# Rounding normalised rows on GpSimd and laying out their transposed halves with ScalarE, in the tokenising and quantised-attention stage of a vision tower

## The chip, the cores and the metric

One core of one Trainium2 chip. The metric is the device time of one execution in microseconds; three runs of the kernel before gave 2012.23, 2013.91 and 2017.13, and their median, 2013.91 us, is the time before.

## What is computed

64 images are cut into 196 patches each and projected to 192 channels; with a class token that makes 197 rows an image. A layer norm, an attention with 12 heads and a mixture of experts follow. What matters here is the step between the layer norm and the attention's first product:

```python
def _layernorm(x, axis=-1, eps=1e-05):
    m = jnp.mean(x, axis=axis, keepdims=True)
    v = jnp.var(x, axis=axis, keepdims=True)
    return (x - m) / jnp.sqrt(v + eps)

def fake_quant(x, n_bits=8):
    qmax = 2 ** (n_bits - 1) - 1
    scale = jnp.maximum(jnp.max(jnp.abs(x)) / qmax, 1e-08)
    q = jnp.clip(jnp.round(x / scale), -qmax - 1, qmax) * scale
    return x + jax.lax.stop_gradient(q - x)

qkv = jnp.einsum('bnc,oc->bno', fake_quant(x), fake_quant(w_qkv)) + b_qkv
```

The rows are normalised, divided by one scale over all of them, and rounded to integers; then query, key and value are products over the 192 channels, and the largest absolute value of each of the three is needed for the next quantisation.

## The kernel before

The kernel runs in stages, each closed by a barrier of all engines: `embed` (patches to rows), `normalise` (the stage that is changed), `attend_maxima`, `attend`, and the expert stages. `normalise` begins with a chain of small VectorE operations (scales, integer weights), then enters a loop, and ends with another short chain.

The rows lie in `p.h` as 98 columns of 128 rows by 192 channels: 64 images by two patch rows, for each of 14 patch columns and 7 pairs of patch rows. The loop takes two columns in a **turn**, so there are 49 turns; seven turns make a **group** (two patch rows of all images). In a turn

- ScalarE writes y = h x rstd + t0 into `y[:, t % 2]`, two instructions of 128x192 (L491);
- TensorE transposes y in fp32: for each of the two columns the first 128 channels (L528) and the last 64 (L529), all into the PSUM bank `pa[t % 2]`;
- VectorE rounds by adding and subtracting MAGIC (12582912.0, 1.5 x 2^23) while it moves both halves from PSUM to the bf16 arrays `x0` (128 channels) and `x1` (64 channels), one instruction for each half (L652), called **spreads** here. An image has 197 places in `x0`, and a turn fills four of them for each of the 64 images, so the output goes out in runs of four bf16 elements.

Once a group's seven turns are in `x0` and `x1`, the products for its columns can run. There are ten **channel pairs** a group (`channels(g, d)`): four matmuls each (L541 over 128 channels, L542 over the other 67 rows, twice), into two of the first four banks of `pq`, alternately banks 0, 1 and 2, 3. After each pair VectorE takes the largest absolute value of both banks (`maxima`, L660), and the pair after next may then use them (semaphore `q_max`).

The order is written out by hand on each engine. TensorE in pass t: the transpositions of turn t + 1, then those pairs of the group before that the list CUTS gives to the pass: 1, 1, 2, 1, 2, 1, 2. VectorE in pass t: the spreads of turn t, then the same pass's maxima. ScalarE runs through the turns, two buffers ahead at most (it waits for `t_done`). A turn's transpositions wait for y and for the spreads of turn t - 2. After the 49 turns the ten pairs of the last group and their maxima stand alone. GpSimd only sets a few rows to 1.0 at the start of the stage.

Of the kernel before, what the change touches and what calls it, by code (L numbers as in the profile page):

```python
# [19 lines left out]
F32 = mybir.dt.float32  # L20
# [4 lines left out]
ALU = mybir.AluOpType  # L25
# [5 lines left out]
D = 192  # L31
SIDE = HW // PATCH
# [6 lines left out]
NG = SIDE // 2  # L39
ROWS = 2 * B  # L40
# [6 lines left out]
MAGIC = 12582912.0  # L47
D1 = D - 128
# [31 lines left out]
def need(eng, sem, value):  # L80

    if isinstance(value, int) and value <= 0:
        return
    eng.wait_ge(sem, value)


def need_apart(eng, sem, value, tick):


    need(eng, sem, value)  # L90
    if not isinstance(value, int):
        eng.sem_inc(tick, 1)
# [110 lines left out]
def turn_maxima(nc, p, bank, values, n, sem):  # L203

    nc.tensor.transpose(bank[0:n, 0:128], values, p.idf[:]).then_inc(sem, 1)


def spread_maxima(nc, p, bank, n, sem):

    nc.tensor.matmul(bank[:, 128:128 + n], p.ones3[0:n, :], p.diag[0:n, 0:n], start=True, stop=True).then_inc(sem, 1)  # L210
# [213 lines left out]
def normalise(p):  # L424

    nc, I = p.nc, p.ins
    NT = NG * SIDE
    with ExitStack() as c:
# [10 lines left out]
        bres = p.sb("bias_rest", [1, 3 * D], F32, c)  # L439
        bpart = p.sb("bias_parts", [1, 3, 3 * D], BF16, c)  # L440
        y = p.sb("y", [ROWS, 2, 2, D], F32, c)
        cy = p.sb("class_y", [128, D], F32, c)
        cq = p.sb("class_q", [128, D], BF16, c)
        pm = p.sb("partition_max", [128, 3], F32, c)
        mx = p.sb("qkv_max", [128, NG, 5, PAIRS], F32, c)
        pa = [p.ps(f"pa{k}", [128, 4, 128], F32, c) for k in range(2)]
        pq = p.ps("pq", [128, 5, 512], F32, c)
        bank = p.ps("maxima", [128, 512], F32, c)
        (ld, chain, chain_a, red, w_t, w_ok, b_in, b_mv, y_ready, t_done, x_ready, cls_t,
         q_done, q_max, red2, eps_ok, max_ok, rows_ok, ones_ok, tick_t) = p.sems(  # L450
            p.early, "b", "ld chain chain_a red w_t w_ok b_in b_mv y_ready t_done x_ready cls_t "
            "q_done q_max red2 eps_ok max_ok rows_ok ones_ok tick_t")
        DOUBLES = ([((q, j), (q, j + 1)) for q in range(PAIRS) for j in (0, 2)]
                   + [((q, 4), (q + 1, 4)) for q in range(0, PAIRS, 2)])
        ND = len(DOUBLES)
        CUTS = [ND * w // (SIDE // 2) for w in range(SIDE // 2 + 1)]

        def chunk(j):
            return min(128, 3 * D - j * 128)

        def columns(g):
            return (1 + 2 * SIDE * g, 2 * SIDE) if g else (0, 2 * SIDE + 1)
        x0, x1 = p.x0, p.x1
        cw1 = p.cw1
        p.cw0 = cw0
        with nc.Block() as block:
            @block.sync
# [12 lines left out]
            @block.scalar  # L480
            def _(act):
                act.wait_ge(eps_ok, 1)
                act.activation(t1[:], p.mv[:, :, 1], ACT.Sqrt, bias=p.col(C_EPS, 0, ROWS)).then_inc(chain_a, 1)
                act.activation(cst[:, 10:11], cst[:, 7:8], ACT.Sqrt, bias=p.col(C_EPS)).then_inc(chain_a, 1)
                act.wait_ge(rows_ok, 1)

                for t in range(NG * SIDE // 2):
                    need(act, t_done, t - 1)
                    for u in range(2):
                        at = 2 * t + u  # L490
                        ins = act.activation(y[:, t % 2, u, :], p.h[:, at, :], ACT.Identity, scale=rstd[:, at:at + 1],  # L491
                                             bias=t0[:, at:at + 1])
                    ins.then_inc(y_ready, 1)

            @block.gpsimd
            def _(pool):
                pool.memset(x1[D1:KB], 1.0).then_inc(ones_ok, 1)
                pool.wait_ge(ones_ok, 1)

            @block.tensor  # L500
            def _(pe):

                pe.wait_ge(max_ok, 1)
                turn_maxima(nc, p, bank, pm[:], 3, red)
                pe.wait_ge(max_ok, 2)
                spread_maxima(nc, p, bank, 3, red)
                pe.wait_ge(w_ok, 1)
                pw = pq[:].bitcast(BF16)
                for t in range(5):
                    rows = 128 if t < 4 else 64  # L510
                    nc.tensor.transpose(pw[:, 0, t * 128:t * 128 + rows], wq[0:rows, t, 0:128], p.idb[0:rows, 0:rows])
                    nc.tensor.transpose(pw[0:D1, 1, t * 128:t * 128 + rows], wq[0:rows, t, 128:D], p.idb[0:rows, 0:rows])
                for t in range(2):
                    rows = 128 if t < 1 else 64
                    nc.tensor.transpose(pw[:, 2, t * 128:t * 128 + rows], wq[0:rows, 5 + t, 0:128], p.idb[0:rows, 0:rows])
                    last = nc.tensor.transpose(pw[0:D1, 3, t * 128:t * 128 + rows], wq[0:rows, 5 + t, 128:D],
                                               p.idb[0:rows, 0:rows])
                pe.wait_ge(cls_t, 1)
                nc.tensor.transpose(pw[:, 4, 0:2], cq[0:2, 0:128], p.idb[0:2, 0:2])
                last = nc.tensor.transpose(pw[0:D1, 4, 128:130], cq[0:2, 128:D], p.idb[0:2, 0:2])  # L520
                last.then_inc(w_t, 1)

                def turn(t):
                    b = t % 2
                    pe.wait_ge(y_ready, t + 1)
                    need(pe, x_ready, t - 1)
                    for u in range(2):
                        nc.tensor.transpose(pa[b][:, u, 0:ROWS], y[:, b, u, 0:128], p.idf[0:ROWS, 0:ROWS])  # L528
                        done = nc.tensor.transpose(pa[b][0:D1, 2 + u, 0:ROWS], y[:, b, u, 128:D], p.idf[0:ROWS, 0:ROWS])  # L529
                    done.then_inc(t_done, 1)  # L530

                def channels(g, d):
                    if d == 0:
                        need_apart(pe, x_ready, 7 * (g + 1), tick_t)
                    need_apart(pe, q_max, ND * g + d - 1, tick_t)
                    first, n = columns(g)
                    for k, (q, j) in enumerate(DOUBLES[d]):
                        m = slice(j * 128, j * 128 + chunk(j))
                        o = pq[0:chunk(j), 2 * (d % 2) + k, 0:PB * n].rearrange("p (b x) -> p b x", b=PB)
                        images = slice(PB * q, PB * (q + 1))  # L540
                        nc.tensor.matmul(o, cw0[:, m], x0[:, images, first:first + n], start=True, stop=False)  # L541
                        last = nc.tensor.matmul(o, cw1[:, m], x1[:, images, first:first + n], start=False, stop=True)  # L542
                    last.then_inc(q_done, 1)

                turn(0)
                pe.wait_ge(w_ok, 2)
                pe.wait_ge(ones_ok, 1)
                for g in range(NG):
                    for w2 in range(SIDE // 2):
                        t = g * (SIDE // 2) + w2  # L550
                        if t + 1 < NG * SIDE // 2:
                            turn(t + 1)
                        if g:
                            for d in range(CUTS[w2], CUTS[w2 + 1]):
                                channels(g - 1, d)
                for d in range(ND):
                    channels(NG - 1, d)
                pe.wait_ge(max_ok, 3)
                turn_maxima(nc, p, bank, pm[:], 3, red2)
                pe.wait_ge(max_ok, 4)  # L560
                spread_maxima(nc, p, bank, 3, red2)

            @block.vector
            def _(dve):
# [78 lines left out]

                dve.sem_inc(w_ok, 1)

                def spread(g, w2):
                    t = g * (SIDE // 2) + w2
                    b = t % 2
                    dve.wait_ge(t_done, t + 1)
                    for dst, src, rows in ((x0, pa[b][:, 0:2, :], 128), (x1, pa[b][0:D1, 2:4, :], D1)):  # L650
                        first = 1 + 2 * SIDE * g + 4 * w2
                        ins = dve.tensor_scalar(dst[0:rows, :, first:first + 4].rearrange("p b (u e) -> p b u e", e=2),  # L652
                                                src.rearrange("p u (b e) -> p b u e", e=2), MAGIC, MAGIC, ALU.add, ALU.subtract)
                    ins.then_inc(x_ready, 1)

                def maxima(g, d):
                    dve.wait_ge(q_done, ND * g + d + 1)
# [4 lines left out]

                for g in range(NG):
                    for w2 in range(SIDE // 2):
                        spread(g, w2)
                        if g:
                            for d in range(CUTS[w2], CUTS[w2 + 1]):
                                maxima(g - 1, d)
# [1812 lines left out]
```

## Time and profile before

| | |
|---|---|
| median of three runs | 2013.91 us |
| profiled execution | 2015.43 us, span 2013.5 us |
| busy over the span | PE 74%, VectorE 71%, ScalarE 68%, GpSimd 54% |
| `normalise`, first to last instruction | about 285 to 430 us of the span |
| its loop of turns and channel pairs | about 311 to 422 us |

In the rows below PE is TensorE's matmuls, PEld its weight loads, DVE VectorE, ACT ScalarE, POOL GpSimd. Times are microseconds from the start of the span unless ns is written. Tile names are those of the program's buffers without their numbers: `xq_t` is x0 and x1, `pa` the transpositions, `qkv_max` the maxima, `x_transposed` and `tp` those of the stage before. A line of a timeline can hold several instructions of one kind (x2); its length is then from the first's start to the last's end, and instructions of one engine overlap a little. The bracket at the end is the idle time in front and what ended it.

### The profile page before, as it was taken

The numbers are of one execution on the slowest core, as the hardware profiler recorded it, in microseconds if no ns is written. First come the engines' busy times: TensorE is split into PE (matmuls) and PEld (weight loads), VectorE is DVE, ScalarE is ACT, GpSimd is POOL, SyncE is SP. The second block draws the span as 40 slices with busy tenths as digits, with TensorE's granted clock in tenths as the row PEclk, the third lists the DMA queues.
The fourth block names the chain that finished last, engine by engine and source line by source line (L and its number), as shares of the span: only waits on it lengthen the run. The fifth ranks groups of instructions, "written<-read, shape, count | busy, mean of one in ns | idle before, by whom it ended". The sixth has DMA issues, their size and how long they took to land. (4 is left out here: it accounts for less than half of the span.)

```text
span 2013.5 us, 49200 instructions
## 1 busy us (share of the span) xinstructions
PE 1491.8 (74%) x12152; PEld 986.3 (49%) x12153; DVE 1425.9 (71%) x3598; ACT 1361.4 (68%) x3957; POOL 1095.7 (54%) x1852
## 2 busy tenths in 40 slices
PE   6999957856656565664488885888882999995664
PEld 5999954421111111111244443445441988885563
DVE  2554559977777777786466666788886777675798
ACT  1333324419999999999599995777662776665675
POOL 2333330036666666664355553477775788887454
PEclk9999988965555555555555555555555999998887
DMA  7664410002222222221544543544533555554995
GB/s 297 251 244 175 183 40 1 1 25 81 87 76 85 76 75 76 79 93 55 120 137 137 149 147 116 167 154 152 153 131 111 138 139 142 139 147 115 296 288 155
DMA packets 184973, 263.31 MB, mean 131 GB/s; under 512 B 28372, under 2 KB 147363, under 8 KB 180328
## 3 DMA queue, kind: packets, MB, share of 16 engines
q1 hardware_dynamic: 137456, 202.16, 32.1%
q0 software_dynamic: 19840, 39.17, 5.5%
q10 hardware_dynamic: 27540, 20.52, 3.3%
q8 instruction: 41, 0.67, 0.1%
q14 instruction: 96, 0.79, 0.1%
HBM read 149.17 MB, written 108.01 MB: 128 GB/s over the span
## 5 line engine op out<-in xcount | busy, mean ns | idle before, releaser
L956 ACT ACTIVATE exps_summed<-s,neg_shift 128x197 f32<-128x197 f32 x1184 | 481.9, 535 | 32.1 <-POOL neg_shift L830 30.1
L956 ACT ACTIVATION_READ_ACCUMULATOR exps_summed<-s,neg_shift (+1 forms) x1184 | 339.2, 317 | 0.0
L993 DVE TENSOR_REDUCE score_max<-s 128x788 f32 (+3 forms) x320 | 285.9, 893 | 66.5 <-PE s L900 58.8
L1353 ACT ACTIVATE exps<-st,scalars 128x788 f32<-128x788 f32 (+1 forms) x320 | 246.4, 892 | 17.1 <-PE st L1262 17.1
L2034 POOL DMA_INDIRECT expert_sums<-y_tile,row_places x216 | 218.2, 1010 | 60.5 <-issue 28.6
L384 PE MATMUL mm<-w_tok,x_transposed 128*128 128x192 f32 x1176 | 209.4, 329 | 0.8 <-ACT x_transposed L345 0.8
L345 ACT COPY x_transposed<-tp 128x768 f32<-128x768 f32 x98 | 78.1, 798 | 176.8 <-PE tp L376 176.8
L384 PEld LDWEIGHTS mm<-w_tok,x_transposed 128*128 128x128 f32 x1176 | 190.8, 192 | 1.2 <-ACT x_transposed L345 1.2
L1173 POOL TENSOR_SCALAR probs<-exps 128x788 bf16<-128x788 f32 (+1 forms) x160 | 130.0, 819 | 101.9 <-ACT exps L1353 101.8
L367 POOL TENSOR_SCALAR x_patches<-x_tile 128x768 f32<-128x768 f32 x98 | 81.5, 832 | 187.8 <-PE tp L376 172.1
L900 PE MATMUL s<-k_int,qk_int 16*128 16x197 bf16 x768 | 98.7, 354 | 108.8 <-ACT exps_summed L956 106.0
L1173 DVE TENSOR_SCALAR probs<-exps 128x788 bf16<-128x788 f32 (+1 forms) x160 | 94.0, 588 | 107.8 <-ACT exps L1353 75.0
L830 POOL TENSOR_TENSOR neg_shift<-score_max,neg_alpha 128x4 f32<-128x4 f32 (+1 forms) x320 | 63.7, 199 | 147.3 <-DVE score_max L993 128.1
L1577 POOL DMA_INDIRECT listed_rows<-z_rows_a,row_index x99 | 103.7, 1047 | 63.3 <-DVE row_index L1759 33.8
L2127 ACT ACTIVATE g<-dn,down_bias 128x256 f32<-128x256 f32 x216 | 90.5, 470 | 68.7 <-PE dn L2076 64.2
L978 DVE TENSOR_SCALAR qkv_y<-pqk,scalars 128x394 f32<-128x394 f32 (+1 forms) x192 | 116.8, 609 | 16.8 <-POOL v_slots L818 13.0
L409 DVE TENSOR_TENSOR h_rows_all<-mm,posb 128x192 f32<-128x192 f32 x98 | 35.1, 358 | 130.3 <-PE mm L384 130.3
L908 PE MATMUL s<-k_int,qk_int 16*64 16x197 bf16 x768 | 59.7, 369 | 88.6 <-ACT exps_summed L956 87.9
L769 POOL TENSOR_SCALAR qk_int<-qkv_y,scalars 128x394 bf16<-128x394 f32 x96 | 122.2, 1273 | 1.2 <-DVE qkv_y L978 0.7
L900 PEld LDWEIGHTS s<-k_int,qk_int 16*128 16x128 bf16 x768 | 26.2, 106 | 196.6 <-ACT exps_summed L956 179.4
L1577 POOL DMA_INDIRECT listed_rows<-z_rows_b,row_index x99 | 100.1, 1011 | 30.2 <-issue 27.1
L1262 PE MATMUL st<-q_shifted,k_ones 32*128 32x197 bf16 x768 | 79.6, 352 | 41.8 <-ACT exps L1353 27.7
(413 smaller groups left out, 4432.8 us busy)
## 6 DMA issues: line engine op xcount, KB each, us to landing
x_tile<-in_x SPq DMA_DIRECT2D x21, 1792.0 KB, 10.9
z_tile<-listed_rows SPq DMA_DIRECT2D x108, 196.0 KB
v_ints<-v_slots SPq DMA_DIRECT2D x32, 480.0 KB
v_slots_in<-v_ints SPq DMA_DIRECT2D x32, 480.0 KB, 3.7
q_ints<-qk_int SPq DMA_DIRECT2D x32, 295.5 KB
k_ints<-k_int SPq DMA_DIRECT2D x32, 295.5 KB
q_shifted<-q_ints SPq DMA_DIRECT2D x32, 295.5 KB, 3.6
k_ones<-k_ints SPq DMA_DIRECT2D x32, 295.5 KB, 4.5
```

Of the source, the lines that this page charges most:

```text
L367: pool.tensor_scalar(xs[:, w % 2, :].rearrange("p (f w) -> p f w", w=PATCH), src, 1.0, 0.0, ALU.mult, ALU.add).then_inc(xs_ready, 1)
L384: last = nc.tensor.matmul(mm[t % 2][:, 0:D], xt[:, t % 2, k * ROWS:(k + 1) * ROWS], w_tok[:, k, :], start=(k == 0), stop=(k == KCH - 1))
L769: pool.tensor_scalar(qk[:, s, g], y[:, g % 2], p.col(C_MQ), None, ALU.subtract).then_inc(used, 1)
L900: ins = nc.tensor.matmul(o[:, 2 * b + m, 0:SEQ], qk[lo:lo + HD, s, g, m * SEQ:m * SEQ + 128], kk[lo:lo + HD, s, g, m * SEQ:(m + 1) * SEQ], ...
L956: act.activation(gone[:, w % 2, k], ps[(turn + w) % 3][:, k, 0:SEQ], ACT.Exp, scale=alpha, bias=nb[:, s, to:to + 1], accum_out=p.lsum[:, b ...
L978: dve.tensor_scalar(y[:, f % 2, 0:w], pqk[:, f % 2, 0:w], p.col(C_CQK if f < GRP else C_CV), p.col(C_MQ), ALU.mult, ALU.add).then_inc(y_re ...
L993: dve.tensor_reduce(columns(m, u), src, op=ALU.max, axis=AXL.X).then_inc(max_done, 1)
L1173: eng.tensor_scalar(pr[:, s, at(u):at(u) + size(u), 0:SEQ], ex[:, v % 4, 0:size(u)], 1.0, 128.0, ALU.mult, ALU.add).then_inc(sem, 1)
L1353: act.activation(ex[:, v % 4, 0:size(u)], src, ACT.Exp, scale=alpha, bias=p.col(C_LNSA)).then_inc(e_ready, 1)
L1577: pool.indirect_dma_start(p.zs[:, :], bass.IndirectOffsetOnAxis(ap=idx[0:rows, s, 4 * a + t:4 * a + t + 1], axis=0), z[0:rows, s, t, :], N ...
L2034: pool.indirect_dma_start(p.yD[:, :], bass.IndirectOffsetOnAxis(ap=to[:, k, t:t + 1].bitcast(U32), axis=0), y[:, k, t, :], None, bounds_ch ...
L2127: act.activation(g[:, k % 2, m], pd[k % 2][:, m], ACT.Gelu, scale=1.0 / WSCALE, bias=p.db[:, bass.ds(e * 2 + m, 1)]).then_inc(gs, 1)
```

## The change

GpSimd rounds a turn's rows before they are transposed: it adds MAGIC and then -MAGIC to the 128x384 values of `y[:, t % 2]` and writes fp32 to a new buffer `yr`. TensorE transposes `yr`, still in fp32. The first 128 channels go to `pa[t % 2]` as before; the last 64 go to another bank: the bank of the maxima (`bank`) in even turns and the fifth bank of `pq` in odd turns. What was a spread becomes a plain copy: ScalarE copies the first 128 channels of every turn, and the last 64 of the even turns, behind the y of two turns later; VectorE copies the last 64 channels of the odd turns (24 of 49), where the spreads of the turn stood. Semaphore `x_ready` is split into `x0_act`, `x1_act` and `x1_dve`; `r_ready` comes from GpSimd. ScalarE's y now waits for the rounding two turns back instead of the transpositions, and GpSimd waits for those.

```diff
+        yr = p.sb("y_rounded", [ROWS, 2, 2, D], F32, c)
...
+        def turned_to(x, rows, t):
+            first = 1 + 4 * t
+            return x[0:rows, :, first:first + 4].rearrange("p b (u e) -> p b u e", e=2)
+        def first_channels(t):
+            return pa[t % 2][:, 0:2, :]
+        def last_channels(t):
+            b = pq[:, 4] if t % 2 else bank[:]
+            return b[0:D1, 0:2 * ROWS].rearrange("p (u n) -> p u n", u=2)
+        def by_image(v):
+            return v.rearrange("p u (b e) -> p b u e", e=2)
...
-                for t in range(NG * SIDE // 2):
-                    need(act, t_done, t - 1)
+                def copies(t):
+                    act.wait_ge(t_done, t + 1)
+                    act.copy(turned_to(x0, 128, t), by_image(first_channels(t))).then_inc(x0_act, 1)
+                    if t % 2 == 0:
+                        act.copy(turned_to(x1, D1, t), by_image(last_channels(t))).then_inc(x1_act, 1)
+                for t in range(TURNS):
+                    need(act, r_ready, t - 1)
...
                     ins.then_inc(y_ready, 1)
+                    if t >= 2:
+                        copies(t - 2)
+                copies(TURNS - 2)
+                copies(TURNS - 1)
...
+                for t in range(TURNS):
+                    pool.wait_ge(y_ready, t + 1)
+                    need(pool, t_done, t - 1)
+                    pool.tensor_scalar(yr[:, t % 2], y[:, t % 2], MAGIC, -MAGIC, ALU.add, ALU.add).then_inc(r_ready, 1)
...
                 def turn(t):
-                    pe.wait_ge(y_ready, t + 1)
-                    need(pe, x_ready, t - 1)
+                    pe.wait_ge(r_ready, t + 1)
+                    need(pe, x0_act, t - 1)
+                    need(pe, x1_dve if t % 2 else x1_act, t // 2)
                     for u in range(2):
-                        nc.tensor.transpose(pa[b][:, u, 0:ROWS], y[:, b, u, 0:128], p.idf[0:ROWS, 0:ROWS])
-                        done = nc.tensor.transpose(pa[b][0:D1, 2 + u, 0:ROWS], y[:, b, u, 128:D], p.idf[0:ROWS, 0:ROWS])
+                        nc.tensor.transpose(first_channels(t)[:, u], yr[:, b, u, 0:128], p.idf[0:ROWS, 0:ROWS])
+                        done = nc.tensor.transpose(last_channels(t)[:, u], yr[:, b, u, 128:D], p.idf[0:ROWS, 0:ROWS])
...
-                        need_apart(pe, x_ready, 7 * (g + 1), tick_t)
-                    need_apart(pe, q_max, ND * g + d - 1, tick_t)
+                        turns = (SIDE // 2) * (g + 1)
+                        pe.wait_ge(x0_act, turns)
+                        pe.wait_ge(x1_act, (turns + 1) // 2)
+                        pe.wait_ge(x1_dve, turns // 2)
+                    need(pe, q_max, ND * g + d - 1)
...
-                def spread(g, w2):
-                    t = g * (SIDE // 2) + w2
-                    b = t % 2
+                def odd_turn(t):
                     dve.wait_ge(t_done, t + 1)
-                    for dst, src, rows in ((x0, pa[b][:, 0:2, :], 128), (x1, pa[b][0:D1, 2:4, :], D1)):
-                        first = 1 + 2 * SIDE * g + 4 * w2
-                        ins = dve.tensor_scalar(dst[0:rows, :, first:first + 4].rearrange("p b (u e) -> p b u e", e=2),
-                                                src.rearrange("p u (b e) -> p b u e", e=2), MAGIC, MAGIC, ALU.add, ALU.subtract)
-                    ins.then_inc(x_ready, 1)
+                    dve.tensor_copy(turned_to(x1, D1, t), by_image(last_channels(t))).then_inc(x1_dve, 1)
...
-                        spread(g, w2)
+                        t = g * (SIDE // 2) + w2
+                        if t % 2:
+                            odd_turn(t)
```

## Rows read from the trace of the kernel before

**Rows 1.** Busy time by stretch (us; in brackets instructions), granted clock, DMA share, GB/s.

```profile
311.30:321.00 9.70, 8.94 (x42) 5.68 (x43) 6.97 (x17) 7.68 (x17) 0.00 (x0) 0.66 0.01 2
...
336.00:351.00 15.00, 12.45 (x68) 6.56 (x68) 14.94 (x25) 6.89 (x14) 0.00 (x0) 1.00 0.00 1
...
408.00:422.00 14.00, 11.55 (x44) 3.78 (x41) 12.67 (x13) 0.00 (x0) 0.00 (x0) 0.88 0.00 0
```

**Rows 2.** Groups by line and shape, VectorE: count, busy us, mean ns, idle before.

```profile
L660 DVE TENSOR_REDUCE qkv_max<-pq 128x2 f32<-128x896 f32 x48 | 50.6, 1077 | 1.2 <-PE pq L542 1.1
...
L652 DVE TENSOR_SCALAR xq_t<-pa 128x256 bf16<-128x256 f32 x49 | 22.4, 458 | 1.8 <-PE pa L529 1.3
L652 DVE TENSOR_SCALAR xq_t<-pa 64x256 bf16<-64x256 f32 x49 | 21.5, 438 | 0.0
```

**Rows 3.** Timeline of VectorE, 335 to 350 us: start, length, line, count, idle before.

```profile
335.13 0.79 DVE L652 TENSOR_SCALAR xq_t<-pa 128x256 bf16<-128x256 f32 x2
...
339.25 2.07 DVE L660 TENSOR_REDUCE qkv_max<-pq 128x2 f32<-128x896 f32 x2
341.23 0.79 DVE L652 TENSOR_SCALAR xq_t<-pa 128x256 bf16<-128x256 f32 x2
341.93 1.06 DVE L660 TENSOR_REDUCE qkv_max<-pq 128x2 f32<-128x896 f32 x1
...
350.18 0.79 DVE L652 TENSOR_SCALAR xq_t<-pa 128x256 bf16<-128x256 f32 x2
```

**Rows 4.** Timeline of TensorE, 342 to 343 us.

```profile
342.17 0.30 PE L528 MATMUL pa<-ident_f,y 128*128 128x128 f32 x1 [0.81 <-DVE xq_t L652]
...
342.63 0.36 PE L541 MATMUL pq<-xq_t,w_qkv 128*128 128x448 bf16 x1
...
343.44 0.36 PE L541 MATMUL pq<-xq_t,w_qkv 128*128 128x448 bf16 x1
```

**Rows 5.** Timeline of ScalarE, 317 to 342 us.

```profile
316.93 3.69 ACT L491 ACTIVATE y<-h_rows_all,row_tmp,rstd 128x192 f32<-128x192 f32 x8 [0.25 <-PE pa L529]
...
340.48 0.98 ACT L491 ACTIVATE y<-h_rows_all,row_tmp,rstd 128x192 f32<-128x192 f32 x2 [1.08 <-PE pa L529]
```

**Rows 6.** Groups by line and shape, ScalarE, other stages.

```profile
L345 ACT COPY x_transposed<-tp 128x768 f32<-128x768 f32 x98 | 78.1, 798 | 176.8 <-PE tp L376 176.8
...
L2134 ACT COPY y_tile<-up 128x384 f32<-128x384 f32 x108 | 51.7, 478 | 7.8 <-DMA expert_sums<-y_tile,row_places 6.5
```

**Rows 7.** Groups by line and shape, VectorE, a later stage.

```profile
L2160 DVE TENSOR_TENSOR z_lo<-zt,z_hi 128x256 f16<-128x256 f32 x108 | 45.4, 420 | 26.9 <-ACT z_hi L2120 26.6
```

**Rows 8.** Groups by line and shape, GpSimd.

```profile
L769 POOL TENSOR_SCALAR qk_int<-qkv_y,scalars 128x394 bf16<-128x394 f32 x96 | 122.2, 1273 | 1.2 <-DVE qkv_y L978 0.7
...
L367 POOL TENSOR_SCALAR x_patches<-x_tile 128x768 f32<-128x768 f32 x98 | 81.5, 832 | 187.8 <-PE tp L376 172.1 <-DMA x_tile<-in_x 15.7
...
L793 POOL TENSOR_SCALAR v_slots<-qkv_y 128x192 bf16<-128x192 f32 x64 | 21.4, 350 | 3.9 <-issue 2.8 <-DVE qkv_y L978 0.2
```

**Rows 9.** Timeline, 408 to 422 us.

```profile
408.22 2.06 DVE L660 TENSOR_REDUCE qkv_max<-pq 64x2 f32<-64x896 f32 x2
...
410.33 0.55 PE L541 MATMUL pq<-xq_t,w_qkv 128*128 128x448 bf16 x1
...
412.04 1.09 DVE L660 TENSOR_REDUCE qkv_max<-pq 128x2 f32<-128x896 f32 x1 [0.41 <-PE pq L542]
...
413.53 8.61 DVE L660 TENSOR_REDUCE qkv_max<-pq 128x2 f32<-128x896 f32 x8 [0.40 <-PE pq L542]
...
414.68 0.38 PE L541 MATMUL pq<-xq_t,w_qkv 128*128 128x448 bf16 x1 [0.30 <-DVE qkv_max L660]
```

**Rows 10.** Timeline, opening of the loop.

```profile
311.39 0.47 PE L528 MATMUL pa<-ident_f,y 128*128 128x128 f32 x1 [3.71 <-DVEq L644]
...
319.41 0.37 PE L541 MATMUL pq<-xq_t,w_qkv 128*128 128x464 bf16 x1
...
320.45 1.13 DVE L660 TENSOR_REDUCE qkv_max<-pq 128x2 f32<-128x928 f32 x1 [0.98 <-PE pq L542]
```

More of the change, by code:

```diff
@@ L448, in normalise @@
         bank = p.ps("maxima", [128, 512], F32, c)
[L449 to L452, printed above, removed]
+        (ld, chain, chain_a, red, w_t, w_ok, b_in, b_mv, y_ready, r_ready, t_done, x0_act, x1_act, x1_dve, cls_t,
+         q_done, q_max, red2, eps_ok, max_ok, rows_ok, ones_ok) = p.sems(
+            p.early, "b", "ld chain chain_a red w_t w_ok b_in b_mv y_ready r_ready t_done x0_act x1_act x1_dve cls_t "
+            "q_done q_max red2 eps_ok max_ok rows_ok ones_ok")
         DOUBLES = ([((q, j), (q, j + 1)) for q in range(PAIRS) for j in (0, 2)]
@@ L464, in normalise @@
         cw1 = p.cw1
+        TURNS = NG * SIDE // 2
+        def turned_to(x, rows, t):
[8 more added lines that the diff above has]
+            return v.rearrange("p u (b e) -> p b u e", e=2)
         p.cw0 = cw0
```

## The prediction

> **What bounds the kernel now.** First the busy table by stretch [rows 1], because the page's shares (PE 74%, VectorE 71% over the whole span) mix stages with different limits. The edited loop runs from 311 to 422 us, and there VectorE is busy 14.95 of every 15.00 us. TensorE has 12.4, ScalarE 6.9 (46%), GpSimd none. So here the bound is VectorE and nothing else, and a gain can be no larger than what this 111 us stage gives.
>
> Next the groups by line [rows 2]: VectorE runs two things only, 98 spreads (49 at 0.458, 49 at 0.438 us) and 70 maxima (about 1.08 us). Then VectorE's timeline [rows 3], since instructions overlap and the pace matters more than the duration: a spread pair shows 0.79 us but the maximum behind it starts 0.70 after it, so one spread costs 0.35; two maxima take 1.98 up to the next spread, so one costs 1.00. A group of seven turns takes 350.18 - 335.13 = 15.05 us, and 14 x 0.35 + 10 x 1.00 = 14.9 explains it. TensorE [rows 4] is next in line: a turn's four transpositions take 0.44 us (0.46 in the row, which stands behind a wait), a channel pair 0.81 (342.63 to 343.44), so a group needs 7 x 0.44 + 10 x 0.81 = 11.2. The margin under VectorE is therefore large before the change and thin after it.
>
> The profiled execution took 2015.43 us, 1.5 above the median of 2013.91. I make the sum against the former and subtract 1.5 at the end.
>
> **The change part by part.**
>
> Removed from VectorE: 98 spreads. Added: 24 copies of 64x256 (call one an odd copy). I price one at the 0.35 of a spread, its nearest row [rows 2, 3]: same tile, same scattered output, same 256 elements. VectorE's own work for two groups, now seven odd copies and twenty maxima, is 7 x 0.35 + 20 x 1.00 = 22.45, or 11.2 a group. If nothing else bound, that would be the result. The Trainium skill (VectorE: DVE Perf Modes, the perf-mode tier table) lets a copy out of PSUM reach at most twice the plain rate; the spreads here, tensor_scalar from PSUM, show no sign of it. By that rule the 21 odd copies among the maxima could give back up to half of 21 x 0.35, an estimate of 3.7 us more gain; I leave it out.
>
> Added to ScalarE: 49 copies of 128x256 and 25 of 64x256. The trace has no such copy, but it has others out of PSUM [rows 6]: 0.478 at 384 elements and 0.798 at 768, 0.833 ns an element, which gives 0.371 at 256. y's rows take 0.98 for two and 3.69 for eight, so one behind another costs 0.45 and overlaps its forerunner by 0.08 of its 0.53; a copy behind another then costs 0.29 [rows 5]. A turn is then 2 x 0.45 + 1.5 x 0.29 = 1.34 to 2 x 0.49 + 1.5 x 0.37 = 1.54 us, a group 9.4 to 10.8. The unknown is the output in runs of four bf16 elements, which ScalarE writes nowhere before. VectorE pays hardly anything for it: 0.458 against 0.420 for a contiguous 128x256 [rows 2, 7]. Lower bound 0.37, upper bound 0.80, the longest plain copy out of PSUM in [rows 6]; I take 0.37, as the sister engine's row is nearest.
>
> Added to GpSimd: 49 additions over 128x384. Two-immediate operations took 0.832 at 768 elements and 0.350 at 192 [rows 8], 0.84 ns an element, so 0.51; upper bound 1.27, the slow 128x394 form with a column operand. It sits between y and the transposition: transposed (turn t), rounding of t+2, transposed (t+2) is 0.64 + 0.05 + 0.51 + 0.11 = 1.3 us, and 2.1 at the upper bound, against two turns, some 3.6 us. Work of two turns on TensorE and VectorE covers it; so it costs nothing in the groups and at most 0.8 in the opening.
>
> Changed for TensorE: the same four fp32 transpositions, into other banks. What changes is whom a turn waits for. Turn t+2 needs the halves of turn t laid out. ScalarE does its copies about a turn after the transposition, in time. For an odd turn VectorE's copy is needed, and it stands in VectorE's queue behind the maxima of the pass before. Before the change the same wait is there, 0.81 us long in front of the turn at 342.17 [rows 4], but VectorE was never idle for it.
>
> So I walk two groups pass by pass. Ingredients: channel pair 0.81 on TensorE, its maximum ready 1.00 after its start (last of four matmuls at 0.60, 0.36 long, 0.03 to VectorE); a pair waits for the maximum two before and starts 1.15 after that one's start [rows 9]: 413.53 to 414.68. An odd copy ends 0.09 after the next maximum's start (0.44 long, started 0.35 ahead); TensorE follows 0.15 later (342.02 to 342.17 [rows 3, 4]), transposes for 0.44, and the next maximum is ready 1.00 after that: 0.09 + 0.15 + 0.44 + 1.00 = 1.68. Where the pass with the odd copy has one maximum, VectorE is through in 1.00 and idles 0.68; where it has two, 2.00 covers it. With the fixed cuts (passes of 1, 1, 2, 1, 2, 1, 2 maxima) and the odd turns in passes 0, 2, 4, 6 of one group and 1, 3, 5 of the next, a single maximum follows an odd copy four times in two groups: 4 x 0.68. The two-bank exchange itself (a maximum, its pair, the maximum two on: 2.15 for two) costs 0.15 at three other places. Two groups take 22.45 + 2.72 + 0.45 = 25.6 us against 30.1.
>
> Groups: before, the first maximum starts at 320.45 [rows 10] and the sixtieth ends at 410.28 (408.22 + 2.06 [rows 9]), 89.8 us. After: three times 25.62, less the first odd copy of 0.35, plus the 0.06 by which a maximum's duration passes its pace, 76.6. Gain 13.3. Bounds: without the 0.68 waits it is 3 x 22.9, gain 21.4; with copies of 0.80 ScalarE paces it at 0.90 + 1.5 x 0.72 = 1.98 a turn, 13.8 a group, gain 7.5.
>
> Opening: before, turns 1 to 8 are spaced by VectorE, and the first pair starts at 319.41 [rows 10]. After, ScalarE spaces them. Turn 1 still waits for the weights and starts at 311.39, done 312.5. Until the halves of turn 6 stand, ScalarE does nine copies and five pairs of y: 9 x 0.29 + 5 x 0.90 = 7.1 to 9 x 0.37 + 5 x 0.98 = 8.2, so to 320.1 in the middle; turn 8 (0.1 + 0.44, or twice 0.44 at the 1.2 GHz level) and 1.00 (1.71 at that level, 410.33 to 412.04 [rows 9]) give a first maximum at 321.6 to 322.8, against 320.45. I take 2.0 lost. Bounds 0.6 and 5.4 (8.2 on ScalarE, the lower clock, and two more passes under it at twice 1.25).
>
> Tail: the last ten maxima end at 422.14, 11.86 after the sixtieth, though the exchange alone needs 10.8; the granted clock there is 0.88, and the pair at 410.33 runs at the lower level [rows 1, 9]. After, TensorE comes to the tail denser. I take 0.7 gained, bounds 0 and 1.1.
>
> Sum: -13.3 + 2.0 - 0.7 = -12.0. From 2015.43 that is 2003.4; against the median, 2001.9.
>
> **The rivals.** *The odd copies do not hold TensorE up.* If the waits of 0.68 vanish, gain 21.4 - 2.0 + 0.7 = 20, time 1994. For it: the copies might be faster. Against: VectorE's queue order is fixed, and the wait is in the trace already.
>
> *ScalarE becomes the bound*, because scattered bf16 writes are slow on it. At 0.80 a copy the groups gain 7.5, the opening loses 9 x 0.43 = 3.9 more: net 2.3, time 2011.6. From about 0.85 a copy on, the kernel is slower. Nothing in the rows speaks for it except that the form is missing.
>
> *TensorE loses its clock.* The granted clock was 0.66 in the opening, where TensorE begins with turns alone, 1.00 in the groups, 0.88 in the tail [rows 1], so part of the opening and of the tail ran at the lower of the two levels (1.2 GHz). After the change the opening is sparser (0.88 us of work per 1.5), so the channel pairs may begin at 1.2 GHz. A group there costs TensorE at most twice 11.2, or 22.4, instead of 12.8. It decides after a little over one group: 12 / 9.6; held through all six it would be 46 slower, 2060. Against: with pairs TensorE works 11.2 of 12.8 us, denser than the 11.2 of 15.05 that ran at 1.00. The Trainium skill (TensorE: Matmul & The Clock Gate, Part 1) says that the throttled state is the default and activity releases it; the rows agree: 1.00 where TensorE is busy 12.4 of 15.
>
> **How the numbers follow.** A difference under about 0.3% (6 us; the three runs shown spread over 4.9) can't be told from none. Forecast, gain 8 to 16: 0.60, all of it faster. No hold-up: 0.15, faster. ScalarE the bound: 0.15, split 0.04 faster, 0.08 same, 0.03 slower. Clock: 0.10, split 0.02, 0.04, 0.04. Faster 0.81, same 0.12, slower 0.07. The range is 1994, the first rival, to 2009, the dear bounds of opening and copies together; above it lie most of the last two rivals, 0.17, below it 0.03.
>
> **What would show it.** VectorE's period of two groups near 25.6 with idle of about 0.7 before four maxima; ScalarE's copies at 0.37; GpSimd's additions near 0.5; the first maximum near 322; busy share of VectorE in the groups near 0.88 and of ScalarE some 0.8. The prediction is wrong if ScalarE's copies take over 0.6, if TensorE waits for ScalarE rather than VectorE in the groups, or if the clock is under 1.00 after 330.

## The result and the profile after

The changed kernel takes 2009.58 us (median of 17 runs, 2005.78 to 2012.48); the kernel before, on the same chip, 2014.23 us. The ratio is 0.9978, with a 95% interval of 0.9970 to 0.9985. That is 4.65 us or 0.22% less. The interval lies wholly under 1, so the kernel is faster, but by less than the 0.3% (6 us) that the prediction asked for before it calls two times different; 12.0 us less was forecast, and 2009.58 is just above the range's upper end of 2009. The profiled execution of after took 2012.48 us, its span is 2010.7.

The stretches, in the columns of [rows 1]:

```profile
311.30:321.00 9.70, 7.14 (x28) 4.54 (x28) 1.58 (x4) 7.95 (x20) 8.13 (x6) 0.50 0.01 2
321.00:336.00 15.00, 14.65 (x70) 7.79 (x68) 10.59 (x13) 12.03 (x30) 12.33 (x9) 0.81 0.00 0
336.00:351.00 15.00, 13.66 (x78) 7.36 (x76) 12.78 (x15) 10.66 (x27) 11.04 (x9) 1.00 0.00 1
...
396.00:408.00 12.00, 11.00 (x50) 4.01 (x47) 11.23 (x13) 1.25 (x3) 0.00 (x0) 1.00 0.00 0
```

In the groups VectorE fell from 14.94 of 15 us to 12.78 [rows 1], as the change intends. But GpSimd, idle before, is now busy 8.13 of the opening's 9.7 us and 11.04 of 15 in the groups. The opening runs wholly at a granted clock of 0.50 where it had 0.66, and the low clock reaches on into 321 to 336. The groups by line and shape, 305 to 414 us, say why (columns as in [rows 2]; 47 of the 49 roundings fall into this window):

```profile
L529 POOL TENSOR_SCALAR y_rounded<-y 128x384 f32<-128x384 f32 x47 | 69.8, 1497 | 22.8 <-PE pq L561 12.5 <-PE maxima L561 9.8
...
L506 ACT CAST xq_t<-pa 128x256 bf16<-128x256 f32 x49 | 23.1, 471 | 27.7 <-PE maxima L561 13.6 <-PE pq L561 13.6
...
L508 ACT CAST xq_t<-maxima 64x256 bf16<-64x256 f32 x25 | 11.6, 463 | 0.0
...
L683 DVE CAST xq_t<-pq 64x256 bf16<-64x256 f32 x24 | 10.9, 456 | 8.6 <-PE pq L561 8.6
```

A rounding takes 1.497 us, three times the 0.51 forecast and more than the upper bound of 1.27. ScalarE's copies take 0.47 and 0.46 instead of 0.37; the odd copy, 0.456, is a spread's price.

The opening on GpSimd's timeline:

```profile
308.04 1.50 POOL L529 TENSOR_SCALAR y_rounded<-y 128x384 f32<-128x384 f32 x1 [4.78 <-PE maxima L561]
312.87 11.75 POOL L529 TENSOR_SCALAR y_rounded<-y 128x384 f32<-128x384 f32 x8 [3.33 <-PE pq L561]
```

and on TensorE's:

```profile
318.81 0.48 PE L560 MATMUL pa<-ident_f,y_rounded 128*128 128x128 f32 x1 [0.35 <-POOL y_rounded L529]
...
320.29 0.47 PE L560 MATMUL pa<-ident_f,y_rounded 128*128 128x128 f32 x1 [0.36 <-POOL y_rounded L529]
...
321.75 0.47 PE L560 MATMUL pa<-ident_f,y_rounded 128*128 128x128 f32 x1 [0.35 <-POOL y_rounded L529]
...
322.66 0.59 PE L576 MATMUL pq<-xq_t,w_qkv 128*128 128x464 bf16 x1
...
326.61 0.38 PE L560 MATMUL pa<-ident_f,y_rounded 128*128 128x128 f32 x1
```

Eight roundings run without a gap, 1.46 us apart, and each turn of TensorE waits for one. The first channel pair starts at 322.66 against 319.41 [rows 10], with matmuls of 0.59 us, the length at the lower clock (0.37 in [rows 10]); only at 326.61 are they short again.

VectorE's timeline over two groups and in the tail:

```profile
321.44 0.46 DVE L683 CAST xq_t<-pq 64x256 bf16<-64x256 f32 x1 [2.48 <-PE pq L561]
324.45 1.13 DVE L689 TENSOR_REDUCE qkv_max<-pq 128x2 f32<-128x928 f32 x1 [2.54 <-PE pq L577]
...
338.72 0.45 DVE L683 CAST xq_t<-pq 64x256 bf16<-64x256 f32 x1
339.07 1.06 DVE L689 TENSOR_REDUCE qkv_max<-pq 128x2 f32<-128x896 f32 x1
340.80 2.09 DVE L689 TENSOR_REDUCE qkv_max<-pq 128x2 f32<-128x896 f32 x2 [0.66 <-PE pq L577]
...
354.51 3.23 DVE L689 TENSOR_REDUCE qkv_max<-pq 128x2 f32<-128x896 f32 x3
357.66 0.46 DVE L683 CAST xq_t<-pq 64x256 bf16<-64x256 f32 x1
...
363.77 1.09 DVE L689 TENSOR_REDUCE qkv_max<-pq 128x2 f32<-128x896 f32 x1 [0.16 <-PE pq L577]
364.78 0.45 DVE L683 CAST xq_t<-pq 64x256 bf16<-64x256 f32 x1
...
399.34 14.09 DVE L689 TENSOR_REDUCE qkv_max<-pq 128x2 f32<-128x896 f32 x13
```

Two groups take 364.78 - 338.72 = 26.06 us, with the idle of 0.66 behind an odd copy and a single maximum, as walked. The first maximum starts at 324.45, 4.0 later than the 320.45 of [rows 10] (3.8 later if both are counted from the start of turn 1, 311.60 and 311.39); the last ends at 399.34 + 14.09 = 413.43. Before, the loop ended at 413.53 + 8.61 = 422.14 [rows 9]. So the edited loop gains 8.7 us, and half of it is missing from the measured time.

Most of the rest goes in the next stage, `attend_maxima`. It runs over 32 couples of images, and GpSimd marks each by the same operation (`q_ends`). The first and the last of them, before:

```profile
440.30 0.53 POOL L784 TENSOR_TENSOR q_ends<-qk_int,q_rows 128x60 bf16<-128x60 bf16 x2
...
927.26 0.53 POOL L784 TENSOR_TENSOR q_ends<-qk_int,q_rows 128x60 bf16<-128x60 bf16 x2
```

and after:

```profile
430.83 0.54 POOL L815 TENSOR_TENSOR q_ends<-qk_int,q_rows 128x60 bf16<-128x60 bf16 x2
...
921.75 0.54 POOL L815 TENSOR_TENSOR q_ends<-qk_int,q_rows 128x60 bf16<-128x60 bf16 x2
```

From the first to the last it took 927.26 - 440.30 = 486.96 us before and takes 921.75 - 430.83 = 490.92 now, 4.0 more, though no line of this stage changed. Most couples follow each other 15.6 us apart; three take longer, where the stage's hardware loop (six couples an iteration) goes round: 18.4 to 18.6 before, 19.5 to 19.6 after. These three edges make 3.2 of the 4.0. GpSimd's timeline at such an edge, before:

```profile
571.32 0.20 POOL L830 TENSOR_TENSOR neg_shift<-score_max,neg_alpha 128x4 f32<-128x4 f32 x1 [3.29 <-issue]
571.70 0.35 POOL L812 TENSOR_SCALAR v_ends<-qkv_y 128x192 bf16<-128x192 f32 x1 [0.18 <-issue]
572.24 1.00 POOL L818 TENSOR_TENSOR v_slots<-v_ends,end_rows 128x192 bf16<-128x192 bf16 x2 [0.19 <-POOL v_ends L812]
```

and after:

```profile
562.17 0.20 POOL L861 TENSOR_TENSOR neg_shift<-score_max,neg_alpha 128x4 f32<-128x4 f32 x1 [3.39 <-issue]
562.55 0.35 POOL L843 TENSOR_SCALAR v_ends<-qkv_y 128x192 bf16<-128x192 f32 x1 [0.18 <-issue]
564.13 1.00 POOL L849 TENSOR_TENSOR v_slots<-v_ends,end_rows 128x192 bf16<-128x192 bf16 x2 [1.22 <-issue]
```

The stall of 3.3 us in which the engine waits for nothing the profile shows was there already; a second one of 1.22 has joined it two instructions on. The change puts 99 more instructions into GpSimd's program ahead of this loop (49 roundings, their waits, two others), so the same loop stands at another place of it.

The two profiled spans differ by 2.8 us only. Between the edited loop and the first couple the profile after is 0.8 shorter (17.40 for 18.16), but behind the last couple it is 2.7 longer (1088.92 for 1086.20). Nothing was changed there, and in the eleven profiles of this document this last piece takes between 1084.5 and 1089.1 us. That 8.7 less 4.0 comes so near to the 4.65 of the medians is therefore in part luck; the profiles are not that exact.

### The profile page after: what moved, and what is told of

The parts are those of the page before. It is cut to its first block and busy times, and to the rows that moved or that the text cites. A ratio compares the mean times of both kernels' runs of the same rounds, so it can differ in the third digit from the quotient of the medians.

```text
span 2010.7 us, 49305 instructions
## 1 busy us (share of the span) xinstructions
PE 1491.7 (74%) x12152; PEld 988.0 (49%) x12153; DVE 1397.9 (70%) x3524; ACT 1386.5 (69%) x4031; POOL 1173.8 (58%) x1901
## 5 line engine op out<-in xcount | busy, mean ns | idle before, releaser
L367 POOL TENSOR_SCALAR x_patches<-x_tile 128x768 f32<-128x768 f32 x98 | 81.7, 834 | 186.9 <-PE tp L376 171.2
## 6 DMA issues: line engine op xcount, KB each, us to landing
x_tile<-in_x SPq DMA_DIRECT2D x21, 1792.0 KB, 11.2
```

Of the source, the lines that this page charges most:

```text
L367: pool.tensor_scalar(xs[:, w % 2, :].rearrange("p (f w) -> p f w", w=PATCH), src, 1.0, 0.0, ALU.mult, ALU.add).then_inc(xs_ready, 1)
```

## The experiments

Ratios are to the kernel before on the same chip. "Stage" is the time from the first to the last couple of `attend_maxima`.

**The hold-up.** Theory: the odd copy's place behind the maxima holds up TensorE. Rival: two groups take 26 us because ScalarE's copies or GpSimd's roundings pace them. The copy goes one pass earlier in VectorE's queue:

```diff
-                        if t % 2:
-                            odd_turn(t)
+                        if t % 2 == 0 and t + 1 < TURNS:
+                            odd_turn(t + 1)
```

> Only the order on VectorE is changed: the copy of an odd turn stands one pass earlier in its queue, ahead of the maxima of the pass before. Theory (turn t+2 waits for the odd copy, which waits behind maxima; that is the 0.66 us idle in front of a maximum, four times in two groups): the idle goes, two groups take about 23.2 us instead of 26.06, the loop is 8 us shorter and the kernel near 2001. Rival (GpSimd's rounding at 1.50 us a turn, or ScalarE, sets the pace in the groups too): two groups stay at about 26, the time at 2009.6.

2004.13 us, ratio 0.9943 (0.9928 to 0.9957). VectorE's timeline of this kernel:

```profile
340.82 0.46 DVE L683 CAST xq_t<-pq 64x256 bf16<-64x256 f32 x1
...
350.43 1.09 DVE L689 TENSOR_REDUCE qkv_max<-pq 128x2 f32<-128x896 f32 x1 [0.16 <-PE pq L577]
...
360.06 2.08 DVE L689 TENSOR_REDUCE qkv_max<-pq 64x2 f32<-64x896 f32 x2 [0.19 <-PE pq L577]
...
364.61 0.46 DVE L683 CAST xq_t<-pq 64x256 bf16<-64x256 f32 x1
```

The waits of 0.66 are gone, only the exchange's 0.16 and 0.19 are left, and two groups take 364.61 - 340.82 = 23.79. So neither ScalarE nor GpSimd sets 26.06. The gain was put too high, though: the loop ends at 408.51, 4.9 sooner than in the changed kernel and not 8, for the first maximum comes 0.65 later in this profile and TensorE has no idle time left (busy 15.00 of 15.00 us from 336 to 351).

**The rounding's form.** One multiplication by 1.0 and one addition on GpSimd; MAGIC is taken off again by the copies, on ScalarE through a bias:

```diff
-                    pool.tensor_scalar(yr[:, t % 2], y[:, t % 2], MAGIC, -MAGIC, ALU.add, ALU.add).then_inc(r_ready, 1)
+                    pool.tensor_scalar(yr[:, t % 2], y[:, t % 2], 1.0, MAGIC, ALU.mult, ALU.add).then_inc(r_ready, 1)
...
-                    act.copy(turned_to(x0, 128, t), by_image(first_channels(t))).then_inc(x0_act, 1)
+                    act.activation(turned_to(x0, 128, t), by_image(first_channels(t)), ACT.Identity, bias=neg[:]).then_inc(x0_act, 1)
```

> GpSimd does y x 1.0 + MAGIC only (one multiplication by one and one addition, the form of the stage before); the subtraction of MAGIC goes into ScalarE's copies (as a bias) and into the odd copies. Theory (it is the form of two additions that costs GpSimd 1.50 us, and that paces the opening at 1.46 us a turn): GpSimd's rows fall to about 0.51, the first maximum comes at about 322 instead of 324.45, the groups stay at 26.06 for two, the kernel gains about 2.4 us more, near 2007. Rival (fp32 over 384 columns costs GpSimd that much whatever the operations): rows stay near 1.5, ScalarE's copies get 0.1 dearer, time 2009.6 or a little above.

2009.54 us, ratio 0.9970 (0.9960 to 0.9979): no faster than the changed kernel. The groups by line and shape:

```profile
L507 ACT ACTIVATE xq_t<-pa,neg_magic 128x256 bf16<-128x256 f32 x49 | 28.2, 576 | 23.3 <-PE maxima L562 13.7 <-PE pq L562 9.3
L530 POOL TENSOR_SCALAR y_rounded<-y 128x384 f32<-128x384 f32 x47 | 24.1, 512 | 69.0 <-PE pq L562 32.4 <-PE maxima L562 19.5 <-ACT y L515 17.1
```

Same tile, same shape, same engine: 512 ns instead of 1497. The price is that of two additions (with these immediates), not of the fp32 write or the place. But the first maximum comes at 323.48, only 1.0 earlier where 2.4 was expected: with a bias ScalarE's copies take 0.576, and TensorE's turns now wait for them:

```profile
317.86 0.45 PE L561 MATMUL pa<-ident_f,y_rounded 128*128 128x128 f32 x1 [0.52 <-ACT xq_t L509]
319.18 0.47 PE L561 MATMUL pa<-ident_f,y_rounded 128*128 128x128 f32 x1 [0.24 <-POOL y_rounded L530]
320.81 0.45 PE L561 MATMUL pa<-ident_f,y_rounded 128*128 128x128 f32 x1 [0.52 <-ACT xq_t L509]
```

Two turns take 320.81 - 317.86 = 2.95, the pace of the slow rounding again. A rounding of 0.51 with ScalarE's plain copies was not run, so it stays open what the slow rounding alone costs the opening.

**The place of GpSimd's later loop.** The kernel before gets 98 increments more on GpSimd (99 instructions as compiled), in a stage where it idles, and nothing else; the changed kernel gets 28 (29 as compiled), so that the loop stands 128 places further than in the kernel before:

```diff
+                for _ in range(98):
+                    pool.sem_inc(pad, 1)
```

> The kernel before, with 98 increments of an unused semaphore on GpSimd where it stands idle in the stage, so that GpSimd's later instructions lie 99 places later, as the change moves them. Theory (the 3.6 us that the changed kernel gives back after the stage come from where GpSimd's loop lies in its instruction stream): this stage's end doesn't move, but in the next stage three loop edges grow by about 1.15 us each, so the kernel is 3 to 4 us slower than before, near 2017.5. Rival (the give-back is chance of a run or comes from the earlier start): no difference, 2014.2.

> The changed kernel, with 28 such increments behind the last rounding, so that GpSimd's later instructions lie 128 places later than before in all. Theory (placement, with a period of 128 instructions): the three edges fall back to what they were before, the gain of the stage stays whole, 8 us under before, near 2006. Rival (no placement effect, or another period): 2009.6 as the changed kernel, or some other change at the edges.

The first: 2019.61 us, ratio 1.0015 (1.0005 to 1.0026); the edited loop ends at 421.80 as ever, the stage takes 491.93 instead of 486.96, the edges 20.0 to 20.1, and GpSimd's timeline has the second stall in front of another instruction:

```profile
571.53 0.20 POOL L832 TENSOR_TENSOR neg_shift<-score_max,neg_alpha 128x4 f32<-128x4 f32 x1 [3.44 <-issue]
573.38 0.35 POOL L814 TENSOR_SCALAR v_ends<-qkv_y 128x192 bf16<-128x192 f32 x1 [1.65 <-issue]
```

The second: 2005.80, ratio 0.9954 (0.9941 to 0.9968); the edges are back at 18.5 to 18.6 and the stage at 488.28. So more instructions ahead of the loop take the 4 us, without any of the change's work, and still more of them, which put it at another place, give 2.6 of the 4.0 back. The 1.3 that stay are not at the edges: one couple of each iteration takes 15.9 us instead of 15.6.

**The opening.** The first seven turns go the old way (TensorE transposes y, VectorE spreads), GpSimd and ScalarE's copies begin with turn 7; then nine turns (`SIDE // 2 + 2`), so that the hand-over falls behind the first channel pair:

```diff
+        HEAD = SIDE // 2
...
-                for t in range(TURNS):
+                for t in range(HEAD, TURNS):
                     pool.wait_ge(y_ready, t + 1)
...
-                        if t % 2:
+                        if t < HEAD:
+                            spread(t)
+                        elif t % 2:
                             odd_turn(t)
```

> The first seven turns are done the old way (TensorE transposes y itself, VectorE spreads and rounds both halves, GpSimd and ScalarE's copies begin with turn 7). If the loss at the opening comes from GpSimd's 1.50 us rounding pacing the first turns, the first maximum is back at 320.0 to 320.9, the full clock comes as early as before, the two groups' 26.06 stays, and the loop ends near 409.5 to 410: 3.5 to 4 us faster than the changed kernel, ratio to the kernel before near 0.996. Rival: the change's later turns are what counts, the groups begin no earlier than GpSimd lets turns 7 to 13 follow, and the time is that of the changed kernel within 1 us. The three loop edges of the next stage stay near 19.5, as 86 added GpSimd instructions still move its program.

> As the kernel with seven turns done the old way, but nine: the hand-over to GpSimd falls behind the first channel pair. If a rounding of 1.50 us between y and the transposition costs its whole length only where TensorE has no channel pairs to do meanwhile, and the lower clock follows from that gap, then the first maximum is at 320.3 to 320.9 as before the change, the clock doesn't fall back to 0.5 behind 317.3, TensorE's wait in front of turn 9 is under 1 us, and the loop ends near 410 (two more spread turns cost VectorE 1.05). Ratio 0.994 to 0.995. Rival: the wait moves on with the hand-over: TensorE waits some 2 us in front of turn 9, the clock falls, and the second or third maximum comes as late as with seven turns.

Seven turns: 2005.90 us, ratio 0.9951 (0.9937 to 0.9964), but the first maximum comes at 323.92, not at 320.5. TensorE's timeline:

```profile
317.51 0.27 PE L576 MATMUL maxima<-ident_f,y 128*64 128x128 f32 x1
319.75 0.33 PE L575 MATMUL pa<-ident_f,y_rounded 128*128 128x128 f32 x1 [1.97 <-POOL y_rounded L537]
...
321.22 0.47 PE L575 MATMUL pa<-ident_f,y_rounded 128*128 128x128 f32 x1 [0.81 <-POOL y_rounded L537]
...
322.13 0.59 PE L592 MATMUL pq<-xq_t,w_qkv 128*128 128x464 bf16 x1
```

The clock had risen (0.27 at 317.51), then TensorE stood 1.97 us before turn 7, since its rounding lies whole between y and the transposition, and at 321.22 the clock is the lower one again (granted 1.00 in 318 to 320.5 us, 0.50 in 321 to 324). The expectation missed this; so did its rival, since the time did fall. Of that fall the loop gives 1.4 us (its end is 412.03, not 410) and `attend_maxima` 2.0: its edges take 18.5 to 18.8, where 19.5 was expected. So this kernel shows little about the opening. Nine turns: 2004.54, ratio 0.9942 (0.9929 to 0.9954); the wait in front of turn 9 is 1.07 (under 1 was expected), and no matmul behind it is long:

```profile
308.77 0.48 PE L575 MATMUL pa<-ident_f,y 128*128 128x128 f32 x1 [3.70 <-DVEq L695]
...
318.35 0.33 PE L575 MATMUL pa<-ident_f,y_rounded 128*128 128x128 f32 x1 [1.07 <-POOL y_rounded L537]
...
318.84 0.37 PE L592 MATMUL pq<-xq_t,w_qkv 128*128 128x464 bf16 x1
```

In this profiled run the whole loop began early, turn 1 at 308.77 where it is 311.39 before [rows 10], so that its first maximum, 317.32, and its loop end, 406.56, flatter it by some 3 us; the last kernel below, with turn 1 at 311.75, shows 320.30. From turn 1 to the first maximum both take 8.55 us, the kernel before 9.06. Both edits keep GpSimd and ScalarE's copies out of the first turns, so they don't tell the two engines apart; the timeline does, where turns 4 to 8 of the changed kernel wait for the rounding. ScalarE is close behind it there, busy 4.72 of 5.00 us from 316 to 321.

**All together.** First the early copy with GpSimd's program 128 places on; then with seven turns the old way; then with nine.

> The odd copy one pass earlier in VectorE's queue, and 28 semaphore increments behind GpSimd's last rounding, so that its program stands 128 places further than before. If the hold-up of TensorE and the placement of GpSimd's later loop are two separate losses, they add: two groups 23.8, loop end 408.5, loop edges 18.5, and 3.4 us faster than the earlier copy alone (ratio near 0.9925, about 2001). Rival: the placement gain is hidden once the loop ends earlier, or the increments hit something else: no better than 0.9943.

> All three together: first seven turns the old way, odd copies one pass early, 41 increments so that GpSimd's program stands 128 places further than before. If the three losses are separate, first maximum near 320.5, two groups near 23.8, loop end near 404, edges 18.5: about 18 us under the kernel before, ratio 0.991, near 1997. Rival: with the opening repaired something else (ScalarE at 9.4 to 10.8 a group, GpSimd at 1.5 a turn) holds the groups, two groups stay above 24.5 and the ratio above 0.9925.

> Nine turns the old way, odd copies a pass early, GpSimd's program 128 places further than before. If the three losses are separate: first maximum 320.3 to 320.9, two groups 23.8, loop end 404 to 405, loop edges 18.5, some 20 us under the kernel before, ratio 0.990. Rival: the lower clock falls on the first pairs all the same, loop end 407 as with seven turns, ratio 0.9915.

| | time, us | ratio (interval) | first maximum | loop ends | stage |
|---|---|---|---|---|---|
| early copy, place | 2003.64 | 0.9937 (0.9924 to 0.9950) | 325.50 | 409.20 | 488.74 |
| and seven turns | 2000.32 | 0.9917 (0.9901 to 0.9934) | 323.32 | 407.15 | 488.86 |
| and nine turns | 1999.59 | 0.9916 (0.9903 to 0.9929) | 320.30 | 403.97 | 489.42 |

The loop of the last kernel ends 18.2 us sooner than in the kernel before, and 17.0 of them reach the end (2016.56 less 1999.59). Its loop did what was expected; its ratio, 0.9916, missed the 0.990 and lies next to the 0.9915 that the rival named, though no lower clock fell on the first pairs. The kernel with seven turns missed both its loop end (407.15 for 404) and its first maximum (323.32 for 320.5), as the lower clock came there too. In the groups of the last kernel TensorE has become the bound, with VectorE close behind; the stretch of it:

```profile
351.00:366.00 15.00, 14.98 (x87) 8.36 (x85) 14.49 (x17) 12.28 (x32) 12.96 (x10) 1.00 0.01 2
```

What the place adds to the early copy (0.9943 to 0.9937) and what two more turns add to seven (0.9917 to 0.9916) lie within the intervals; the profiles show both, 2.4 us of stage and 3.2 us of loop, but the times don't settle them.

## Why the prediction was wrong

The bound and the groups were right. VectorE set the pace, the odd copy costs what a spread cost, and the walk gave two groups of 25.6 us with waits of 0.68 at single maxima: measured 26.06 with 0.66 (once 0.78), and taking the hold-up away gave 23.79 where the walk without it gives 22.9. That kernel is bound by TensorE, whose 11.2 a group is thus 11.9 when nothing else holds it. The 0.44 missing in two groups lies in VectorE's own work, 26.06 less 2.92 idle is 23.1 instead of 22.45: three maxima in a row take 357.66 - 354.51 = 3.15, not 3.00, and one ahead of an idle counts with its whole 1.06. From the first maximum to the loop's end 14.0 us were forecast (13.3 and 0.7), 12.7 came (101.69 less 88.98). The first sixty maxima took 78.1 instead of 76.6, for the most part three times 0.44; the tail gained 1.0 (10.86 for 11.87), not 0.7.

The first failing term is GpSimd's rounding: 0.51 with a bound of 1.27, measured 1.50. The rows it came from have two immediates too, but pair a multiplication with an addition (L367, L793); the pair of operations belongs to the form. By the sum's own chain (y, rounding, transposition over two turns) 1.50 is indeed hidden in the groups, as the early copy's 23.79 shows. In the opening it is not. The sum let ScalarE space the turns there and gave the rounding 0.8 at most; but GpSimd has no gap from 312.87 on, the turns come every 1.46 us, and turn 8 starts at 321.75 instead of 320.1 plus 0.1. ScalarE had the halves of turn 6 laid out by 320.75:

```profile
320.29 0.46 ACT L508 CAST xq_t<-maxima 64x256 bf16<-64x256 f32 x1
```

The last 1.0 up to turn 8 is the wait for its rounding; with the rounding of 0.512 turn 8 starts at 320.81. The opening loses 4.0, not 2.0: 1.5 of the excess is this later start, and the rest the lower clock in the first pair, which the 322.8 of the sum had in it. The clock rival is thus true for two pairs, and no further: from 326.61 on the matmuls are short. The first group takes 13.26 for it, from its first maximum to the next group's, where the third takes 12.34.

ScalarE's copies were under-priced too, 0.47 for 0.37, with little effect: one behind another starts 0.30 to 0.32 after it (313.96 to 314.26 in the opening), near the 0.29 taken. That rival did not come.

The second failing step: the sum ended at the loop's last maximum and put everything behind it at nothing, without a reason. Loop gain 8.7, less 4.0 lost in `attend_maxima`, is 4.7, and 4.65 was measured. That the added instructions and the place they give the loop do it is shown. A period of 128 is not: 99 places further the stage takes 490.75 to 491.93 us in four kernels, 128 places 488.28 to 489.42 in four, but 86 give 488.93 and 82 give 489.79, in the kernels with old first turns.

That the stall is the loading of instructions is not shown either. For it speaks that at the loop's edges GpSimd waits for nothing the profile shows, and that a DMA queue of the kind "instruction" is busy there. In the couple at the first edge it moved, before (562.26 to 580.73 us):

```profile
q14 instruction: 5, 0.04, 0.7%
```

and after (553.01 to 572.65 us):

```profile
q14 instruction: 6, 0.05, 0.8%
```

These are packets, MB and share; couples between edges have three at most. It is six at every edge of the four kernels with 99 places, and five again with 128 places, as long as the first turns are the changed ones. Against it speaks that the kernels with old first turns have eight or ten at edges of 18.5 to 19.1 us; the profile doesn't say for which engine a packet is. The Trainium skill (Runtime: NRT & Kernel Launch, Instruction fetch mechanics) says that an engine's instructions come in blocks by a DMA queue of its own and that a branch back to a block no longer held stalls it; the trace agrees in these packets, but they are of 8.2 KB (0.79 MB in 96 over the span before), half of the page's 16 KiB blocks.

The range has an error of its own. Its upper end is said to be the dear bounds of opening and copies together, but these give 7.5 less 5.4 plus 0.7, a gain of 2.8, which is 2011.1 and not 2009. The measured time lies between the two; that it fell outside the stated range by 0.6 us says less than the two steps above.

The doubled rate for copies out of PSUM that was left out of the sum did not show: the odd copy's 456 ns is above the spread's 438. The Trainium skill (VectorE: DVE Perf Modes, Why PSUM operands drop a tier) says just that for fp32, and the table's "at most twice" was the wrong place to read.

## What to carry to other kernels

Price an operation by a row with the same pair of operations, not only the same shape and number of immediates; and where an engine is put between two others, look at the stretch in which nothing else covers it, the pipeline's filling, for its length counts there once a turn. Work behind a wait in an in-order queue belongs as early as its data allow: moving one copy a pass ahead took the ratio from 0.9978 to 0.9943. After any edit compare the untouched stages too, since added instructions alone can cost there (5.0 us of stage here), and count times from the start of the edited loop, which itself moves between profiles (turn 1 starts at 308.77 to 312.65).

## What the runs showed of the hardware

- GpSimd over 128x384 in fp32: two additions 1.497 us, a multiplication and an addition 0.512.
- ScalarE out of PSUM, 128x256 into runs of four bf16: 0.471 us as a plain copy, 0.576 with a bias.
- 98 semaphore increments on GpSimd in a stage where it does nothing made a later stage with a hardware loop 5.0 us longer (486.96 to 491.93), 4.7 of it at the three turns of the loop.
- Waits of 1.97 and 0.81 us on TensorE, 0.7 us of work between them, were followed by the lower clock (granted 1.00, then 0.50); with a single one of 1.07 us it stayed at 1.00.
